# Adding the masked similarity to the scaled rows on VectorE, in place of an identity product on TensorE, in two of four batches

## The chip, the cores and the metric

One core of a Trainium2 chip runs the whole program: attention adjacency, layer norm, routing, a shared feed-forward layer and sixteen experts. The metric is the device time of one execution in microseconds; the median of three runs is compared. TensorE is called PE in the profile (PEld are its weight loads), VectorE DVE, ScalarE ACT, GpSimd POOL, and SyncE, which issues most of the DMAs, SP.

## The reference

Four batches of 512 rows of width 512. What the change touches is the first half:

```python
sim = einsum('bhnd,bhmd->bnm', Q, K) / (sqrt(d) * H)          # 512 x 512 for each batch
threshold = top_k(sim, int(n * 0.3))[0][:, :, -1:]            # k-th largest of each row
A = sigmoid(sim) * (sim >= threshold)
A = (A + swapaxes(A, -1, -2)) * 0.5                           # A plus its transpose
gamma = sigmoid(gamma_raw)
x = x + (1 - gamma) * layernorm(x) + gamma * A
x = x + ffn(layernorm(x))                                     # 16 experts, top 2, and a shared layer
```

With the constants drawn together, a row of the first sum is `x * base_mul + base_add + adj + adj^T`, where `adj` is the masked sigmoid with gamma / 2 in it, and `base_mul`, `base_add` come from the row's mean and variance. `base_add` is added at the very end, with the output.

## The kernel before

The program writes out the order of work of each engine by hand; each engine takes its instructions in that order and waits on counting semaphores. All four batches' rows lie in SBUF as `x_sb[b]`, four tiles of 128 rows by 512 each (`NT` = 4). `GROUP` is 2: batches 0 and 1 go through the threshold search together, then batches 2 and 3. The shared layer works on eight blocks of 256 tokens (block n belongs to batch n // 2), the experts on 256 slots each. Products in fp32 are three products of high and low parts (`three`, L460 to L462).

The stretch that the change touches, from 135 to 163 us:

- *VectorE*: `adjacency(2)` and `adjacency(3)` (L1226) mask the sigmoids into `adj[0]` and `adj[1]`, four instructions each. `scores(0)` (L1234) is one small instruction of the routing of batches 0 and 1. `residual(2)` and `residual(3)` (L1249) make `x_sb = x_sb * base_mul + bank` from PSUM for each of four tiles, with the statistics of a tile (L1243) behind the next tile's instruction, and aggregate them at the end (L1008), which counts `x1_stats` up. Then come `rank(0)` (L1262 on) and `batch_rows_low` (L1360).
- *TensorE*: `turn_adjacency(b)` (L441, L443) fills one bank for each tile i: a product of the identity with `adj`'s tile (512 columns), then four transposes of 128 columns added to it, so that the bank holds `adj + adj^T`. The tiles take turns in two banks, `t0` and `t1`; a tile waits until VectorE has drained the one two before it. The order is `down(2)`, `turn_adjacency(2)`, `turn_adjacency(3)`, the last chunk of `gate_up(3)`, `batch_rows(2, (0, 1))` (L449, transposes of the normed rows `xn`), `down(3)`, and on.
- *ScalarE*: `softplus_part` (L804 to L807, with a table load), `roots(0)` (L812, L813: logarithm and exponential of `score`, which wait for `score_ready`), `result(2)` (L752, `y_sb`), `hidden_high(3, 0)` and `(3, 1)` (L736), `normed(2)` (L700, `xn`, waits for `norm_ready`), `hidden_values(3, 2)` (L720 `silu_g`, with a table load, and L730 `up_u`), `batch_rows_high(2, (0, 1))` (L799, `xT_hi`), `hidden_high(3, 2)`.
- *POOL*: `base(2)`, the products of block 2, `base(3)` (L1523 to L1530, a few instructions on four columns), `add_shared(2)` (L1572, a DMA that waits for `result(2)`), `hidden_product(3, 0)` and `(3, 1)` (L1551), `hidden_low(3, 0)` and `(3, 1)` (L1557, which wait for `hidden_high`), `norm(2)` and `norm(3)` (L1511 to L1543, which wait for `x1_stats`), `hidden_product(3, 2)`, `hidden_low(3, 2)`, `add_shared(3)`.
- *SP*: `store_residual(b)` (the rows to `out`) and `store_rows(b)` (`xn` to `xn_rows`), batch after batch.

`down(3)` on TensorE waits for `hidden_low(3, m)` of each of its three chunks m. After it TensorE goes on with blocks 4 to 7, the gate and the tables of slots, and then with the loop over the experts.

Of the kernel before, what the change touches and what calls it, by code (L numbers as in the profile page):

```python
# [26 lines left out]
ALU = mybir.AluOpType  # L27
# [49 lines left out]
def build(nc, x, ctxT, WqT, WkT, gamma_raw, gateT, gate_b, W1T, W3T, W2T, Ws1T, Ws3T, Ws2T, out):  # L77
    B, N, D = x.shape
    DC = ctxT.shape[1]
    E, _, DK, I = W1T.shape  # L80
    T = B * N
    NT = N // P
# [14 lines left out]
    GROUP = 2  # L97
# [10 lines left out]
    with ExitStack() as ctx:  # L108
        def sb(name, shape, dt=F32):
            return ctx.enter_context(nc.sbuf_tensor(name, shape, dt))  # L110

        def sem(name):
            return ctx.enter_context(nc.semaphore(name))
# [10 lines left out]
        ident = sb("ident", [P, P])  # L124
# [14 lines left out]
        x_sb = [sb(f"x_sb{r}", [P, NT, D]) for r in range(3)]  # L139
# [14 lines left out]
        for r in range(2):  # L154
            for name, shape, parts in (("w1", [P, DK, I], (w1_hi, w1_lo)), ("w3", [P, DK, I], (w3_hi, w3_lo)),
# [12 lines left out]
        adj = [sb("adj0", [P, NT, N]),  # L168
               nc.alloc_sbuf_tensor_at("adj1", [P, NT, N], F32, offset=set0_base + 2 * sim_bytes)]
# [34 lines left out]
        base_mul = sb("base_mul", [P, B, NT])  # L204
# [72 lines left out]
        sim_ready, base_ready = sem("sim_ready"), sem("base_ready")  # L277
        tanh_done = sem("tanh_done")
        sim_stats, std_ready = sem("sim_stats"), sem("std_ready")
        sig_ready, adj_ready = sem("sig_ready"), sem("adj_ready")  # L280
        probe_ready, signs_ready = sem("probe_ready"), sem("signs_ready")
        x_stats, x_moments = sem("x_stats"), sem("x_moments")
        x1_stats, norm_ready = sem("x1_stats"), sem("norm_ready")
        xn_ready, xn_stored = sem("xn_ready"), sem("xn_stored")

# [103 lines left out]
        def _(pe):  # L389
            def take(name):  # L390

                which, k = turns[name]
                if k:
                    pe.wait_ge(drained[which], k)
                return bank[which], filled[which]
# [40 lines left out]
            def turn_adjacency(b):  # L436

                pe.wait_ge(adj_ready, NT * (b + 1))
                for i in range(NT):
                    dst, done = take(("adjT", b, i))  # L440
                    nc.tensor.matmul(dst[:, :], ident[:, :], adj[b % 2][:, i, :], start=True, stop=False)  # L441
                    for j in range(NT):
                        last = nc.tensor.matmul(dst[:, j * P:(j + 1) * P], adj[b % 2][:, j, i * P:(i + 1) * P],  # L443
                                                ident[:, :], start=False, stop=j == NT - 1, is_transpose=True)
                    last.then_inc(done, 1)

            def turn_rows(dst, src):
# [60 lines left out]
            def slot_table(b):  # L508
                pe.wait_ge(hot_ready, b + 1)
                if b == 0:  # L510
                    _, done = take(("table",))
                dst, done = bank["t1"], filled["t1"]
                for k in range(2):
                    for j in range(NT):
                        last = nc.tensor.matmul(dst[:, 0:3 * COLS], row_hot[b % 2][:, k, j, :],  # L515
                                                col_hot[b % 2][:, :, k, j, :], start=(b == k == j == 0),
                                                stop=(b == B - 1 and k == 1 and j == NT - 1))
                last.then_inc(done if b == B - 1 else hot_read, 1)
# [73 lines left out]
            similarity(2)  # L592
            similarity(3)
            turn_adjacency(0)
            batch_rows(0)
            pe.wait_ge(shared_split, 2)
            gate_up(0, 0, 1, range(1))
            turn_adjacency(1)
            gate_up(0, 0, 1, range(1, MI))
            gate(0)  # L600
# [12 lines left out]
            gate_up(3, 1, 1, range(1, 2))  # L613
            down(2, 1)
            turn_adjacency(2)
            turn_adjacency(3)
            gate_up(3, 1, 1, range(2, MI))
# [366 lines left out]
        def _(dve):  # L984
# [14 lines left out]
            def given(name):  # L999
                which, k = turns[name]  # L1000
                dve.wait_ge(filled[which], k + 1)
                return bank[which], drained[which]

            def aggregate(last, mv, raw, done):

                chained(last)
                for j in range(raw.shape[1]):
                    last = nc.vector.bn_aggr(mv[:, j, :], raw[:, j, :])  # L1008
                chained(last)
                dve.sem_inc(done, 1)  # L1010
# [211 lines left out]
            def adjacency(b):  # L1222
                dve.wait_ge(sig_ready, b + 1)
                for j in range(NT):
                    q = NT * (b % GROUP) + j
                    nc.vector.scalar_tensor_tensor(out=adj[b % 2][:, j, :], in0=sim[b][:, j, :], scalar=thr[:, q:q + 1],  # L1226
                                                   in1=adj[b % 2][:, j, :], op0=ALU.is_ge,
                                                   op1=ALU.mult).then_inc(adj_ready, 1)

            def scores(g):  # L1230

                at = slice(Q * g, Q * g + Q)
                dve.wait_ge(soft_ready, g + 1)
                nc.vector.scalar_tensor_tensor(out=score[:, at, :], in0=logit[:, at, :], scalar=1e-30,  # L1234
                                               in1=soft[:, at, :], op0=ALU.max, op1=ALU.add).then_inc(score_ready, 1)

            def residual(b):

                def behind(j):

                    which, k = turns[("adjT", b, j)]
                    dve.wait_ge(drained[which], k + 1)
                    return nc.vector.bn_stats(bn[:, j, :], x_sb[b][:, j, :])  # L1243

                for j in range(NT):
                    if j == 0:
                        dve.wait_ge(base_ready, b + 1)
                    src, free = given(("adjT", b, j))
                    nc.vector.scalar_tensor_tensor(out=x_sb[b][:, j, :], in0=x_sb[b][:, j, :],  # L1249
                                                   scalar=base_mul[:, b, j:j + 1], in1=src[:, :],  # L1250
                                                   op0=ALU.mult, op1=ALU.add).then_inc(free, 1)
                    if j:
                        behind(j - 1)
                aggregate(behind(NT - 1), mv_y[b % GROUP], bn, x1_stats)
# [129 lines left out]
            threshold(0, 0, NT, behind=lambda: x_rows(1))  # L1384
            adjacency(0)
            threshold(0, NT, Q, first=lambda: residual(0), behind=lambda: batch_rows_low(0, (0, 1)))
            adjacency(1)
            batch_rows_low(0, (2, 3))
            sampled(sample(1, range(Q)))
            residual(1)  # L1390
            start(1)
            search(1, 0)
# [3 lines left out]
            threshold(1, 0, Q, second=lambda: batch_rows_low(1, (2, 3)))  # L1396
            adjacency(2)
            adjacency(3)
            scores(0)
            residual(2)  # L1400
            residual(3)
            rank(0, 0, Q)
            batch_rows_low(2, range(NT))
# [5 lines left out]
            dve.wait_ge(xn_stored, 16 * B)  # L1409
            spare_slots(0)  # L1410
            scores(1)
            spare_slots(1)
            rank(1, Q, TILES)
# [284 lines left out]
```

## Time and profile before

| | |
|---|---|
| median of the runs | 463.63 us (463.55 to 463.87, 3 runs) |
| profiled execution, its own time | 462.97 us |
| its span | 461.2 us |
| TensorE busy | 400.4 us, 87% |
| VectorE busy | 295.1 us, 64% |
| ScalarE busy | 270.1 us, 59% |
| POOL busy | 199.5 us, 43% |
| mean granted TensorE clock | 0.943 of 2.4 GHz |

All start times below are microseconds from the start of the span of the profiled execution. Busy shares are means over the whole span; what a change in one stretch is worth is read from that stretch alone. In the rows in order of time, instructions of one line that follow each other are drawn together: "x4" in 2.74 us are four instructions, overlapping a little, from the start of the first to the end of the last. The brackets give the idle time of the engine before the row and what ended it. The granted clock is 1.00 at 2.4 GHz and 0.50 at 1.2 GHz.

### The profile page before, as it was taken

The page shows a single profiled execution, that of the slowest core. Times are in us where ns is not written, and L with a number is a line of the kernel's source. Part 1 is how long each engine was busy: PE and PEld are TensorE (multiplying, and loading weights), DVE is VectorE, ACT ScalarE, POOL GpSimd, SP SyncE. Part 2 cuts the span into 40 slices and gives each one's busy share as a digit, 9 for nine tenths or more (in the row PEclk, how much of TensorE's full clock was granted, in tenths as well). Part 3 has the DMA queues.
Part 4 walks back from the last instruction along what each step waited for, and adds up shares of the span by engine and source line. Part 5 has one row for each costly group of instructions (what it writes and reads, how often), then busy time and mean ns, then how long its engine had stood idle before and what let it go on. Part 6 is the DMA issues. An engine that isn't in the chain of part 4 may idle for free.

```text
span 461.2 us, 7829 instructions
## 1 busy us (share of the span) xinstructions
PE 400.4 (87%) x2724; PEld 349.7 (76%) x2724; DVE 295.1 (64%) x687; ACT 270.1 (59%) x485; POOL 199.5 (43%) x181
## 2 busy tenths in 40 slices
PE   5800567988997999999999999999999999999991
PEld 2200236768984789999999999999999999999990
DVE  0499878989965964984345667556657665665720
ACT  3489656247996563644366566666665666566521
POOL 2122440334064422234726556665555665555222
PEclk9865696999998999999999999999999999999996
DMA  7900074223031752033768998888889888889333
GB/s 226 331 10 1 8 270 186 91 93 46 2 48 11 228 175 44 2 48 45 261 126 243 259 269 220 220 212 232 255 261 249 221 210 235 232 255 270 47 45 45
DMA packets 28811, 71.87 MB, mean 156 GB/s; under 512 B 3344, under 2 KB 3600, under 8 KB 28784
## 3 DMA queue, kind: packets, MB, share of 16 engines
q1 hardware_dynamic: 19440, 50.58, 32.6%
q0 software_dynamic: 9344, 20.98, 24.2%
q8 instruction: 12, 0.20, 0.2%
q14 instruction: 15, 0.12, 0.1%
HBM read 50.57 MB, written 20.97 MB: 155 GB/s over the span
## 4 chain that ended last, share of the span: by engine, by line
PE 70%; ACT 14%; DVE 7%; issue 3%; POOL 3%; DMA 1%; POOLq 0%; SPq 0%; DVEq 0%; ACTq 0%
PE gu_bank L460 13%; PE gu_bank L461 13%; PE gu_bank L462 12%; PE y_bank L460 6%; PE y_bank L461 6%; PE y_bank L462 6%; PE bank_t L449 4%; PE bank_t L433 4%; ACT signs L761 4%; ACT signs L772 3%; DVE x_sb L1249 2%; DVE bn L1243 2%; PE bank_t L441 2%; PE bank_t L515 2%; ACT adj L711 1%
## 5 line engine op out<-in xcount | busy, mean ns | idle before, releaser
L460 PE MATMUL gu_bank<-xT_hi,w_hi 128*128 128x256 f32 (+1 forms) x576 | 163.3, 283 | 0.5 <-ACT up_u L730 0.5
L461 PE MATMUL gu_bank<-xT_lo,w_hi 128*128 128x256 f32 (+1 forms) x576 | 162.5, 282 | 0.0
L462 PE MATMUL gu_bank<-xT_hi,w_lo 128*128 128x256 f32 (+1 forms) x576 | 161.6, 281 | 0.0
L1374 DVE TENSOR_TENSOR w_lo<-w_raw,w_hi 128x1408 fp32r<-128x1408 f32 (+1 forms) x48 | 79.8, 1665 | 47.6 <-ACT w_hi L743 47.6
L1595 POOL DMA_INDIRECT out<-y_sb,slot_token x32 | 68.6, 2143 | 87.0 <-ACT y_sb L970 82.1
L460 PEld LDWEIGHTS gu_bank<-xT_hi,w_hi 128*128 128x128 f32 (+1 forms) x576 | 103.7, 180 | 1.4 <-issue 0.5
L462 PEld LDWEIGHTS gu_bank<-xT_hi,w_lo 128*128 128x128 f32 (+1 forms) x576 | 104.2, 181 | 0.0
L461 PEld LDWEIGHTS gu_bank<-xT_lo,w_hi 128*128 128x128 f32 (+1 forms) x576 | 103.6, 180 | 0.8
L743 ACT ACTIVATE w_hi<-w_raw 128x1408 fp32r<-128x1408 f32 (+1 forms) x51 | 71.8, 1408 | 0.4 <-ACT signs L772 0.2
L720 ACT ACTIVATE silu_g<-gu_bank 128x256 f32<-128x256 f32 (+1 forms) x72 | 27.6, 384 | 64.9 <-PE gu_bank L462 63.9
L460 PE MATMUL y_bank<-w_hi,hidden_hi 128*128 128x512 f32 (+1 forms) x144 | 58.7, 408 | 3.6 <-POOL hidden_lo L1557 3.5
L1583 POOL DMA_INDIRECT xn<-xn_rows,slot_token x32 | 52.1, 1627 | 16.0 <-issue 15.3
L462 PE MATMUL y_bank<-w_hi,hidden_lo 128*128 128x512 f32 (+1 forms) x144 | 56.5, 392 | 0.0
L461 PE MATMUL y_bank<-w_lo,hidden_hi 128*128 128x512 f32 (+1 forms) x144 | 56.4, 392 | 0.0
L736 ACT ACTIVATE hidden_hi<-hidden 128x256 fp32r<-128x256 f32 (+1 forms) x72 | 29.7, 412 | 32.9 <-DVE hidden L1432 21.7
L1360 DVE TENSOR_TENSOR xT_lo<-bank_t,xT_hi 128x512 fp32r<-128x512 f32 x48 | 30.9, 686 | 15.8 <-ACT xT_hi L936 8.8
L433 PE MATMUL bank_t<-ctx_sb,left_sb 128*128 128x512 f32 x32 | 16.5, 670 | 27.8 <-ACTq L716 27.8
L1438 DVE TENSOR_TENSOR hidden_lo<-hidden,hidden_hi 128x256 fp32r<-128x256 f32 (+1 forms) x48 | 20.4, 424 | 30.9 <-ACT hidden_hi L736 30.9
L433 PEld LDWEIGHTS bank_t<-ctx_sb,left_sb 128*128 128x128 f32 x32 | 5.6, 208 | 39.7 <-ACT left_sb L684 30.0
L460 PEld LDWEIGHTS y_bank<-w_hi,hidden_hi 128*128 128x128 f32 (+1 forms) x144 | 27.1, 188 | 10.6 <-POOL hidden_lo L1557 3.6
L970 ACT ACTIVATE y_sb<-y_bank,table 128x512 f32<-128x512 f32 x32 | 21.6, 689 | 22.1 <-PE y_bank L462 22.1
L449 PE MATMUL bank_t<-ident,xn 128*128 128x128 f32 x192 | 26.9, 286 | 7.3 <-ACT xn L700 5.7
(186 smaller groups left out, 599.9 us busy)
## 6 DMA issues: line engine op xcount, KB each, us to landing
w_raw<-in_W1T SPq DMA_DIRECT2D x16, 704.0 KB, 5.4
w_raw<-in_W3T SPq DMA_DIRECT2D x16, 704.0 KB, 6.5
w_raw<-in_W2T SPq DMA_DIRECT2D x16, 512.0 KB, 5.0
x_sb<-in_x SPq DMA_DIRECT2D x4, 1024.0 KB, 6.0
out<-x_sb SPq DMA_DIRECT2D x4, 1024.0 KB, 4.7
xn_rows<-xn SPq DMA_DIRECT2D x4, 1024.0 KB, 4.4
out<-y_sb POOLq DMA_DIRECT2D x8, 512.0 KB, 5.9
w_raw<-in_W2T SPq DMA_DIRECT2D x16, 192.0 KB, 5.5
```

The costliest lines, as they stand in the source:

```text
L433: nc.tensor.matmul(dst[:, :], left_sb[:, b % 2, j * P:(j + 1) * P], ctx_sb[:, b % 2, :], start=True, stop=True).then_inc(done, 1)
L449: last = nc.tensor.transpose(dst[:, c * P:(c + 1) * P], src[:, c * P:(c + 1) * P], ident[:, :])
L460: nc.tensor.matmul(dst, w[0], v[0], start=first, stop=False)
L461: nc.tensor.matmul(dst, w[0], v[1], start=False, stop=False)
L462: return nc.tensor.matmul(dst, w[1], v[0], start=False, stop=last)
L720: nc.scalar.activation(silu_g[0:rows, m, :], gu_bank[m][0:rows, 0:CAP], ACT.Silu).then_inc(silu_ready, 1)
L736: nc.scalar.activation(hidden_hi[0:rows, m, :], hidden[0:rows, m, :], ACT.Copy).then_inc(h_hi_ready, 1)
L743: nc.scalar.activation(hi[:, :, :], raw[:, :, :], ACT.Copy).then_inc(ready, 1)
L1360: nc.vector.tensor_tensor(lo, which[:, :].rearrange("p (c t) -> p c t", c=DK), hi.bitcast(F32), ALU.subtract).then_inc(free, 1)
L1374: nc.vector.tensor_tensor(lo[:, :, :], raw[:, :, :], hi[:, :, :].bitcast(F32), ALU.subtract).then_inc(w_split, 1)
L1583: nc.gpsimd.indirect_dma_start(out=x_slots[r][:, a, :], out_offset=None, in_=xn_rows[:, :], in_offset=bass.IndirectOffsetOnAxis(ap=slot_to ...
L1595: nc.gpsimd.indirect_dma_start(out=out_rows[:, :], out_offset=bass.IndirectOffsetOnAxis(ap=slot_token[:, at:at + 1], axis=0), in_=y_sb[e % ...
```

## The change

For batches 2 and 3 alone:

- `turn_adjacency` leaves the identity product out. The first of the four transposes no longer adds to the bank; each transpose writes its own 128 columns. The bank holds `adj^T`.
- VectorE gets `scaled(b)`: four instructions, `x_sb = x_sb * base_mul + adj`, with both inputs in SBUF. They wait for `base_ready` and for `adj` of the batch, and count `x_scaled`.
- `residual(b)` waits for `x_scaled` and adds the bank to `x_sb`, with a tensor_tensor in place of the scalar_tensor_tensor.
- VectorE's order is now `adjacency(2)`, `adjacency(3)`, `scaled(2)`, `residual(2)`, `scores(0)`, `scaled(3)`, `residual(3)`. Before, `scores(0)` stood ahead of both residuals.

```diff
--- before.py
+++ after.py
@@ -280,6 +280,7 @@
         sig_ready, adj_ready = sem("sig_ready"), sem("adj_ready")
         probe_ready, signs_ready = sem("probe_ready"), sem("signs_ready")
         x_stats, x_moments = sem("x_stats"), sem("x_moments")
+        x_scaled = sem("x_scaled")
         x1_stats, norm_ready = sem("x1_stats"), sem("norm_ready")
         xn_ready, xn_stored = sem("xn_ready"), sem("xn_stored")
 
@@ -438,10 +439,12 @@
                 pe.wait_ge(adj_ready, NT * (b + 1))
                 for i in range(NT):
                     dst, done = take(("adjT", b, i))
-                    nc.tensor.matmul(dst[:, :], ident[:, :], adj[b % 2][:, i, :], start=True, stop=False)
+                    if b < GROUP:
+                        nc.tensor.matmul(dst[:, :], ident[:, :], adj[b % 2][:, i, :], start=True, stop=False)
                     for j in range(NT):
                         last = nc.tensor.matmul(dst[:, j * P:(j + 1) * P], adj[b % 2][:, j, i * P:(i + 1) * P],
-                                                ident[:, :], start=False, stop=j == NT - 1, is_transpose=True)
+                                                ident[:, :], start=b >= GROUP, stop=b >= GROUP or j == NT - 1,
+                                                is_transpose=True)
                     last.then_inc(done, 1)
 
             def turn_rows(dst, src):
@@ -1227,6 +1230,15 @@
                                                    in1=adj[b % 2][:, j, :], op0=ALU.is_ge,
                                                    op1=ALU.mult).then_inc(adj_ready, 1)
 
+            def scaled(b):
+
+                dve.wait_ge(base_ready, b + 1)
+                dve.wait_ge(adj_ready, NT * (b + 1))
+                for j in range(NT):
+                    nc.vector.scalar_tensor_tensor(out=x_sb[b][:, j, :], in0=x_sb[b][:, j, :],
+                                                   scalar=base_mul[:, b, j:j + 1], in1=adj[b % 2][:, j, :],
+                                                   op0=ALU.mult, op1=ALU.add).then_inc(x_scaled, 1)
+
             def scores(g):
 
                 at = slice(Q * g, Q * g + Q)
@@ -1245,10 +1257,16 @@
                 for j in range(NT):
                     if j == 0:
                         dve.wait_ge(base_ready, b + 1)
+                        if b >= GROUP:
+                            dve.wait_ge(x_scaled, NT * (b - GROUP + 1))
                     src, free = given(("adjT", b, j))
-                    nc.vector.scalar_tensor_tensor(out=x_sb[b][:, j, :], in0=x_sb[b][:, j, :],
-                                                   scalar=base_mul[:, b, j:j + 1], in1=src[:, :],
-                                                   op0=ALU.mult, op1=ALU.add).then_inc(free, 1)
+                    if b >= GROUP:
+                        nc.vector.tensor_tensor(x_sb[b][:, j, :], x_sb[b][:, j, :], src[:, :],
+                                                ALU.add).then_inc(free, 1)
+                    else:
+                        nc.vector.scalar_tensor_tensor(out=x_sb[b][:, j, :], in0=x_sb[b][:, j, :],
+                                                       scalar=base_mul[:, b, j:j + 1], in1=src[:, :],
+                                                       op0=ALU.mult, op1=ALU.add).then_inc(free, 1)
                     if j:
                         behind(j - 1)
                 aggregate(behind(NT - 1), mv_y[b % GROUP], bn, x1_stats)
@@ -1396,8 +1414,10 @@
             threshold(1, 0, Q, second=lambda: batch_rows_low(1, (2, 3)))
             adjacency(2)
             adjacency(3)
+            scaled(2)
+            residual(2)
             scores(0)
-            residual(2)
+            scaled(3)
             residual(3)
             rank(0, 0, Q)
             batch_rows_low(2, range(NT))
```

## Rows read from the trace of the kernel before

**Rows 1.** The head of the page.

```profile
span 461.2 us, 7829 instructions
```

**Rows 2.** Busy time: length; PE, PEld, DVE, ACT, POOL us; clock, DMA share, GB/s.

```profile
162.80:449.90 287.10, 287.02 (x2130) 269.08 (x2131) 171.06 (x294) 163.20 (x274) 141.54 (x91) 1.00 0.70 184
```

**Rows 3.** The chain that ended last, around 160 us: start, us, what.

```profile
158.26 0.39 DVE mv_y L1008 x4
...
162.79 0.50 PE y_bank L460
```

**Rows 4.** VectorE in order of time: start, us, instruction, [idle before <-releaser].

```profile
52.86 2.74 DVE L1226 SCALAR_TENSOR_TENSOR adj<-sim,thr,adj 128x512 f32<-128x512 f32 x4 [0.79 <-DVE mv_x L1008]
...
135.84 5.87 DVE L1226 SCALAR_TENSOR_TENSOR adj<-sim,thr,adj 128x512 f32<-128x512 f32 x8 [3.81 <-issue]
144.43 0.29 DVE L1234 SCALAR_TENSOR_TENSOR score<-logit,soft 128x128 f32<-128x128 f32 x1 [2.71 <-ACT soft L807]
144.64 1.40 DVE L1249 SCALAR_TENSOR_TENSOR x_sb<-x_sb,base_mul,bank_t 128x512 f32<-128x512 f32 x2
...
150.68 1.28 DVE L1243 BATCH_NORM_STATS2 bn<-x_sb 128x6 f32<-128x512 f32 x2
152.00 0.38 DVE L1008 BATCH_NORM_AGGREGATE mv_y<-bn 128x2 f32<-128x6 f32 x4
152.58 1.41 DVE L1249 SCALAR_TENSOR_TENSOR x_sb<-x_sb,base_mul,bank_t 128x512 f32<-128x512 f32 x2 [0.21 <-DVE mv_y L1008]
...
163.00 1.29 DVE L1360 TENSOR_TENSOR xT_lo<-bank_t,xT_hi 128x512 fp32r<-128x512 f32 x2
```

**Rows 5.** Waits of VectorE from 141 to 159 us: total us, times, longest.

```profile
DVE x_sb L1249 <- PE bank_t L443: 2.4, 3, 1.0
```

**Rows 6.** ScalarE in order of time.

```profile
144.75 0.31 ACT L812 ACTIVATE rough<-score 128x128 f32<-128x128 f32 x1 [0.36 <-DVE score L1234]
...
145.31 1.25 ACT L752 ACTIVATE y_sb<-y_bank,base_add 128x512 f32<-128x512 f32 x2
...
154.43 2.94 ACT L700 ACTIVATE xn<-x_sb,norm_add,norm_mul 128x512 f32<-128x512 f32 x4 [4.13 <-POOL norm_add L1543]
157.38 1.28 ACT L720 ACT_TABLE_LOAD   x1
159.11 0.38 ACT L720 ACTIVATE silu_g<-gu_bank 96x256 f32<-96x256 f32 x1 [0.44 <-PE gu_bank L462]
...
159.65 1.08 ACT L799 ACTIVATE xT_hi<-bank_t 128x512 fp32r<-128x512 f32 x2
161.51 0.42 ACT L736 ACTIVATE hidden_hi<-hidden 96x256 fp32r<-96x256 f32 x1 [0.77 <-POOL hidden L1551]
```

**Rows 7.** POOL in order of time.

```profile
53.07 1.42 POOL L1512 TENSOR_TENSOR base_a<-base_a,neg_half_power 128x4 f32<-128x4 f32 x1
...
149.70 1.51 POOL L1557 TENSOR_TENSOR hidden_lo<-hidden,hidden_hi 128x256 fp32r<-128x256 f32 x2
152.52 0.19 POOL L1511 TENSOR_SCALAR norm_mul<-mv_y 128x4 f32<-128x4 f32 x1 [1.32 <-DVEq L1010]
```

**Rows 8.** TensorE in order of time.

```profile
140.29 1.02 PE L441 MATMUL bank_t<-adj,ident 128*128 128x512 f32 x2
141.15 0.60 PE L443 MATMUL bank_t<-ident,adj 128*128 128x128 f32 x4
...
156.00 0.36 PE L460 MATMUL gu_bank<-xT_hi,w_hi 128*96 128x256 f32 x1
...
158.91 1.03 PE L449 MATMUL bank_t<-ident,xn 128*128 128x128 f32 x8
```

**Rows 9.** Busy time by stretch, columns as in rows 2.

```profile
94.00:98.00 4.00, 2.39 (x13) 1.75 (x11) 3.79 (x14) 2.79 (x5) 2.80 (x4) 1.00 0.01 4
...
142.00:146.00 4.00, 1.62 (x8) 0.83 (x7) 1.57 (x4) 3.52 (x9) 1.51 (x4) 1.00 0.00 0
146.00:150.00 4.00, 4.00 (x13) 2.39 (x12) 1.99 (x4) 1.10 (x3) 2.86 (x4) 0.57 0.33 33
```

## The prediction

> **What bounds the kernel now.** I read four views in this order. First the head of the page: the profiled execution spans 461.2 us [rows 1]; its own time is 462.97 us, 0.66 below the median of the runs, 463.63. Second, the busy time by stretch: from 162.8 to 449.9 us TensorE is busy for 287.02 of 287.10 us at a granted clock of 1.00, that is at 2.4 GHz [rows 2]. So whatever moves the moment at which TensorE enters that stretch moves the end by as much, one for one; nothing behind it has slack to swallow a delay or to pass on a gain. Third, the chain that ended last, around 162.8: it runs through the last row statistics of batch 3 on VectorE at 158.26 and comes out as TensorE's `down(3)` at 162.79 [rows 3]. That product waits for `hidden_lo` of its third chunk, so this is the door into the stretch. Fourth, the order of time on each engine from 135 to 163 us, to see who holds whom there.
>
> VectorE finishes the eight `adjacency` instructions at 135.84 + 5.87 = 141.71, then stands idle for 2.71 us, until ScalarE has the softplus that `scores(0)` needs; `scores(0)` runs at 144.43, and only then `residual(2)` and `residual(3)` [rows 4]. In these two it waits three times for TensorE's transposed adjacency, 2.4 us in all [rows 5].
>
> The row to see on ScalarE is the square root's logarithm at 144.75: it was released by VectorE's `score` [rows 6]. ScalarE takes its instructions in the order of the code, and `roots(0)` stands ahead of `result(2)`, `hidden_high(3, ...)`, `normed(2)` and `hidden_values(3, 2)`. POOL in turn holds `add_shared(2)`, which needs `result(2)`, ahead of `hidden_product(3, 0)`, `hidden_low(3, 1)` and `norm(2)`. So a late `scores(0)` holds up both engines.
>
> **The change, part by part.** *TensorE.* The identity product of a tile takes 0.86 us (the start at 140.29 to that of the transposes at 141.15 [rows 8]); eight go, 6.9 us of TensorE at that clock. But both banks wait for VectorE in this stretch, and TensorE is not the bound of it. The four transposes that stay take 0.60 us. They are filled again in time: the third tile's bank comes free at about 145.1 and VectorE wants it at 146.2.
>
> *Starting the accumulation with a transpose* instead of a product: no row shows it inside `turn_adjacency`, but the transposes of `xn` at 158.91, eight in 1.03 us, start a bank this way [rows 8]; I take no cost, bounds 0 and 0.1 us for a bank.
>
> *VectorE, added.* Eight scalar_tensor_tensor with both inputs in SBUF. Nearest row: `adjacency`, four in 2.74 us at 52.86 [rows 4], so about 0.66 us from one to the next, 2.65 for a batch. `scaled(2)` fills the idle time before the softplus: 141.71 + 2.65 = 144.36 against 144.43. It is free as long as that idle time lasts. Without that cover it would cost 2.65. `scaled(3)` has no such cover and costs 2.65 on VectorE.
>
> *VectorE, replaced.* In eight places the scalar_tensor_tensor from PSUM (0.75 us, two in 1.40) becomes an addition from PSUM. Nearest row: `xT_lo`, two in 1.29, so 0.61 from one to the next against 0.66 [rows 4]: 0.05 each, 0.4 in all.
>
> *The wait for x_scaled* is VectorE's on its own work. A wait of that kind is 0.21 us ahead of the row at 152.58 [rows 4]; two of them, 0.05 to 0.2 each. Queued behind them is only the residual itself, which needs the same data.
>
> *scores(0) moved behind residual(2).* This decides. It issues one VectorE instruction and no transfer. `residual(2)` can start at about 144.4. It has four additions at 0.61 and four statistics at 0.60 (two in 1.28 [rows 4]), 4.84 us, then a tail of 0.1, the aggregation 0.4 and the 0.2 up to the next instruction. So `scores(0)` starts at about 149.95 instead of 144.43, 5.5 us later. (With TensorE as slow as it was there, up to 150.6; with the waits at their low end, 149.7.)
>
> From the start of `scores(0)` everything queued behind it is work, not waiting:
> - to the end of `hidden_low(3, 1)` on POOL: 149.70 + 1.51 - 144.43 = 6.78 us [rows 7]; it holds `rough`, the two `y_sb`, the DMA issue, two products, two `hidden_hi`;
> - `norm(2)`, from 152.52 to the first `xn` at 154.43: 1.91 [rows 6, 7], and 0.05 to reach it. Before, it waited for the statistics; now they are long there;
> - four `xn`: 2.94, and the table load behind them: 1.29 [rows 6];
> - from `silu` to the end of `xT_hi`, 159.11 to 160.73, less 0.02 of overlap: 1.60; before, `silu` had waited 0.44 for TensorE, now TensorE is ahead [rows 6];
> - from `hidden_hi` at 161.51 to TensorE at 162.79: 1.28 [rows 3, 6].
>
> Sum 6.78 + 1.96 + 2.94 + 1.29 + 1.60 + 1.28 = 15.85, so TensorE takes up `down(3)`'s third chunk at 149.95 + 15.85 = 165.8, not 162.79: **3.0 us later**. Bounds of the sum: 2.2 (the two products on POOL without VectorE beside them, the waits at their low end) to 3.8 (`scores(0)` at 150.6).
>
> *What this covers.* The other arm: `scaled(3)` starts at about 150.2, `residual(3)` ends near 158.2 to 158.7, where it ended before (158.64). `norm(3)` follows at once and is done near 160.6; `hidden_product(3, 2)` now waits for ScalarE instead. TensorE leaves the last transposes near 155.5 (before 156.00 [rows 8]) and has `gate_up(3)`'s last chunk, `xn`'s first two tiles (ready near 160.2) and the first two chunks of `down(3)` to do before 165.8; even at 1.2 GHz until 161 it is through by about 165. On SP's queue `xn_rows` of batch 2 goes out some 5 us later and the store of batch 3 behind it; their readers come later than the 3 us.
>
> **A rule weighed.** Beside POOL's small operations of `base(1)`, one at 53.07 taking 1.42 us, VectorE's four at 52.86 took 2.74, no longer than four at their usual spacing [rows 4, 7]; in the eight at 135.84 one was stretched, by some 0.5 us (5.87 against 0.75 + 7 x 0.66). The Trainium skill, SBUF — State Buffer, section "Who interferes with whom", says that a VectorE instruction with two SBUF inputs and a GpSimd one that reads SBUF exclude each other, and the later one waits to the end of the other. By that rule `scaled(2)`, which lies beside `base(3)`'s operations, would wait too. The small operations of rows 7 show VectorE not waiting; the stretched one is the most that I allow, 0.5 us on `scores(0)`, 467.1 us.
>
> **Rivals.**
> 1. *A second stall of the clock.* While TensorE waits for `hidden_lo`, from about 164 to 165.8, its clock may fall. In 142 to 146 TensorE mostly waited (1.62 us busy), and over the next 4 us the granted clock was 0.57, so 4 x 0.43 = 1.7 us of full clock were lost. Around a shorter pause, in 94 to 98, it stayed at 1.00 [rows 9]. The new pause lies between these two. Price 1.7: 468.3 us.
> 2. *VectorE and POOL hold each other up* in `scaled(2)`: 0.5, 467.1 us.
> 3. *The table load costs more than its row.* It is on the path now. It began as the `xn` ended and `silu` ran 0.44 us after its end [rows 6], so the row shows no further cost. The Trainium skill, ScalarE: Activation LUTs, section "What ACT_TABLE_LOAD costs", adds a drain of about 1.38 us to a switch. By that figure, an estimate, 468.0 us.
> 4. *Not slower: the cover holds.* If `scores(0)` were done by 162.79 - 15.85 = 146.9, the other arm would decide: VectorE pays 8 x 0.66 = 5.3 and gets back 2.71 + 2.4 of waiting and 0.4 of shorter additions, 5.5. That gives 463.2 to 463.7, no change. For it: ScalarE is idle for 4.1 us before `xn` at 154.43 [rows 6]. Against it: the 5.5 us of delay are eight VectorE instructions of 0.6 that can't be made shorter, and 146.9 lies before the fourth is through.
> 5. *The freed TensorE time counts:* if VectorE's waits for TensorE and its idle time went without `scaled(3)` taking their place, up to 2.4 us faster, 461.2. Only where `scaled(3)` costs nothing, and no row shows a free place for it.
>
> **How the numbers follow.** Forecast 463.63 + 3.0 = 466.6 us (465.97 for the profiled execution), its own range 465.8 to 467.4: 0.70. Rival 1: 0.13. Rival 2: 0.05. Rival 3: 0.03. Rival 4: 0.07. Rival 5: 0.02. The range 465.4 to 468.6 takes in the first four and leaves out 0.09 and some of the edges. A measurement of this kernel tells 0.2% (0.93 us) from no change. Slower by more: 0.70 + 0.13 + 0.05 + 0.03 = 0.91; within: 0.07; faster: 0.02.
>
> **What would show it.** Right: `score` on VectorE near 150, `rough` on ScalarE released by it after some 5.5 us of idleness, POOL idle before the `out` transfer for some 9 us, `xn` of batch 2 near 158.7, TensorE waiting for `hidden_lo` until about 165.8, and all behind it moved by 3. Each wrong step has its row: scaled(2) ending later than 144.4 (rival 2), a clock below 1.00 after 166 (rival 1), a pause behind the table load (rival 3). If `xn` of batch 2 comes at 158.7 and TensorE's `down(3)` is still at 162.8, my account of who waits is wrong.

## The result

The changed kernel takes 467.61 us (median of five, 467.01 to 469.14), before 463.76 beside it: these medians differ by 3.85 us. The ratio on record is 1.0097, interval 1.0081 to 1.0113, which makes 4.5 us. The direction and the mechanism were forecast; 467.61 lies inside the stated range, 465.4 to 468.6, and 0.2 above the forecast's own, 465.8 to 467.4. The likeliest time, 466.6, was too low by 1. What was short in the profiled execution is the first rival, the second fall of TensorE's clock. In the profiled execution (468.11 us, span 466.3) all of this stretch begins 1.36 us later than in that of before: `adjacency(2)` at 137.20 instead of 135.84. So times are compared by their distance from there.

VectorE of the changed kernel in order of time, the lines that answer to [rows 4]:

```profile
137.20 5.87 DVE L1229 SCALAR_TENSOR_TENSOR adj<-sim,thr,adj 128x512 f32<-128x512 f32 x8 [3.92 <-issue]
143.00 2.73 DVE L1238 SCALAR_TENSOR_TENSOR x_sb<-x_sb,base_mul,adj 128x512 f32<-128x512 f32 x4
145.82 1.28 DVE L1264 TENSOR_TENSOR x_sb<-x_sb,bank_t 128x512 f32<-128x512 f32 x2
...
150.82 0.38 DVE L1011 BATCH_NORM_AGGREGATE mv_y<-bn 128x2 f32<-128x6 f32 x4
151.35 0.29 DVE L1246 SCALAR_TENSOR_TENSOR score<-logit,soft 128x128 f32<-128x128 f32 x1
151.56 2.73 DVE L1238 SCALAR_TENSOR_TENSOR x_sb<-x_sb,base_mul,adj 128x512 f32<-128x512 f32 x4
```

No idle time is left here: `scaled(2)` fills the place of the 2.71 us, and the aggregation at 150.82 comes sooner than before's 152.00, though all began later. But `score` comes 14.15 us after the first `adjacency`, where it was 8.59. Its delay is 5.56 us; 5.5 was forecast.

ScalarE, as [rows 6]:

```profile
151.67 0.31 ACT L815 ACTIVATE rough<-score 128x128 f32<-128x128 f32 x1 [6.04 <-DVE score L1246]
...
152.23 1.25 ACT L755 ACTIVATE y_sb<-y_bank,base_add 128x512 f32<-128x512 f32 x2
...
160.12 2.93 ACT L703 ACTIVATE xn<-x_sb,norm_add,norm_mul 128x512 f32<-128x512 f32 x4 [2.90 <-POOL norm_add L1563]
163.07 1.28 ACT L723 ACT_TABLE_LOAD   x1
164.37 0.38 ACT L723 ACTIVATE silu_g<-gu_bank 96x256 f32<-96x256 f32 x1
...
165.86 0.42 ACT L739 ACTIVATE hidden_hi<-hidden 96x256 fp32r<-96x256 f32 x1
```

The bracket of the first line shows the queue: 6.04 us in which ScalarE waits for `score`, against 0.36 before, with `y_sb`, which needs nothing of it, behind. `silu` waited 0.44 for TensorE before and waits for nothing now.

POOL, as [rows 7]; `base(3)` and then what waits for `y_sb`:

```profile
143.22 1.40 POOL L1532 TENSOR_TENSOR base_a<-base_a,neg_half_power 128x4 f32<-128x4 f32 x1
144.72 1.06 POOL L1547 TENSOR_SCALAR base_a<-base_a,gamma_c 128x4 f32<-128x4 f32 x1
...
154.06 1.26 POOL L1592 DMA_DIRECT2D out<-y_sb  x1 [7.84 <-ACT y_sb L755]
...
156.61 1.52 POOL L1577 TENSOR_TENSOR hidden_lo<-hidden,hidden_hi 128x256 fp32r<-128x256 f32 x2
158.22 0.19 POOL L1531 TENSOR_SCALAR norm_mul<-mv_y 128x4 f32<-128x4 f32 x1
```

POOL is idle for 7.84 us ahead of the transfer (3.45 before; some 9 was forecast, but `base(3)` ends 1.2 us later here), and `norm(2)` at 158.22 follows `hidden_low` at once; in [rows 7] it had waited 1.32 us for the statistics. (The two lines of `base(3)`, 1.02 and 0.27 us before, are stretched beside `scaled(2)`; what they make is not needed until `scaled(3)` at 151.56.)

TensorE, as [rows 3, 8], and its busy time by stretch behind that (columns as in [rows 2]):

```profile
146.56 4.20 PE L445 MATMUL bank_t<-ident,adj 128*128 128x128 f32 x16 [4.00 <-DVE x_sb L1264]
155.13 1.97 PE L445 MATMUL bank_t<-ident,adj 128*128 128x128 f32 x8 [4.36 <-DVE x_sb L1264]
...
167.14 0.50 PE L463 MATMUL y_bank<-w_hi,hidden_hi 96*128 96x512 f32 x1 [2.03 <-POOL hidden_lo L1577]
```

```profile
162.00:168.00 6.00, 3.97 (x20) 2.99 (x19) 3.34 (x27) 4.26 (x8) 1.45 (x3) 1.00 0.69 253
168.00:172.00 4.00, 4.00 (x20) 3.66 (x19) 1.11 (x2) 1.72 (x3) 0.00 (x0) 0.57 0.41 149
```

The third chunk of `down(3)` starts 29.94 us after the first `adjacency`, where it was 26.95: 2.99 later. TensorE has waited 2.03 us for `hidden_lo`. Right behind, for 168 to 172, the granted clock is 0.57, so 4 x 0.43 = 1.7 us of full clock are gone. The chain's last product is another reading of that, before and after:

```profile
449.48 0.25 PE y_bank L462
```

```profile
454.97 0.25 PE y_bank L465
```

From the third chunk to there it was 286.69 us and is 287.83: 1.14 more. At first the fall costs more than that. The next transposes but one, before and after, show it:

```profile
168.01 1.03 PE L449 MATMUL bank_t<-ident,xn 128*128 128x128 f32 x8
```

```profile
173.99 1.04 PE L452 MATMUL bank_t<-ident,xn 128*128 128x128 f32 x8
```

They come 5.22 us behind the third chunk before and 6.85 after, 1.63 later, so 0.5 us of this is taken up again further on. The two profiled executions differ by 468.11 - 462.97 = 5.14 = 1.36 (start) + 2.99 + 1.14 - 0.35 (a shorter end behind the last product).

### The profile page after: what moved, and what is told of

The parts are those of the page before. It is cut to its first block, busy times and chain, and to the rows that moved or that the text cites. A ratio compares the mean times of both kernels' runs of the same rounds, so it can differ in the third digit from the quotient of the medians.

```text
span 466.3 us, 7807 instructions
## 1 busy us (share of the span) xinstructions
PE 397.5 (85%) x2708; PEld 350.4 (75%) x2708; DVE 299.6 (64%) x695; ACT 269.9 (58%) x485; POOL 200.2 (43%) x181
## 4 chain that ended last, share of the span: by engine, by line
PE 62%; DVE 2%; POOL 2%; ACT 2%; issue 1%; POOLq 0%; ACTq 0%; DVEq 0%
PE gu_bank L463 12%; PE gu_bank L464 12%; PE gu_bank L465 12%; PE y_bank L463 6%; PE y_bank L465 6%; PE y_bank L464 6%; PE bank_t L452 4%; PE bank_t L518 2%; DVE x_sb L1238 1%; DVE x_sb L1264 1%; DVE bn L1255 1%; POOL hidden_lo L1577 0%; POOL hidden L1571 0%; POOLq L108 0%; ACT xn L703 0%
## 5 line engine op out<-in xcount | busy, mean ns | idle before, releaser
L1592 POOL DMA_DIRECT2D out<-y_sb x8 | 10.3, 1286 | 58.1 <-ACT y_sb L755 32.8
L452 PE MATMUL bank_t<-ident,xn 128*128 128x128 f32 x192 | 27.9, 292 | 7.8 <-ACT xn L703 6.2
```

What stands on the lines that cost most here:

```text
L452: last = nc.tensor.transpose(dst[:, c * P:(c + 1) * P], src[:, c * P:(c + 1) * P], ident[:, :])
```

## The experiments

The theory: `scores(0)`, moved behind `residual(2)`, holds ScalarE's queue at `roots(0)` and POOL's behind it, and TensorE's third chunk of `down(3)` comes 3 us later. The rivals: VectorE's added instructions cost; a late score costs by itself; TensorE's clock costs. The table has each run's ratio to before and, from its profiled execution, the distance from the first `adjacency` to that third chunk. The two need not move together: the ratio also carries how early the stretch begins and what lies behind the chunk.

| run | ratio (interval) | distance, us |
|---|---|---|
| before | 1 | 26.95 |
| changed | 1.0097 (1.0081 to 1.0113) | 29.94 |
| e10, changed again | 1.0094 (1.0077 to 1.0111) | 29.95 |
| e1, scores first | 1.0053 (1.0033 to 1.0073) | 28.74 |
| e2, before with scores late | 1.0051 (1.0035 to 1.0068) | 28.48 |
| e4, roots late | 1.0014 (1.0003 to 1.0026) | 26.74 |
| e3, batch 2 only | 0.9977 (0.9962 to 0.9993) | 24.85 |
| e6, TensorE busy in the wait | 1.0071 (1.0051 to 1.0091) | 29.89 |
| e7, seven products beside (profiled: one of its four longest) | 1.0031 (1.0009 to 1.0053) | 29.94 |
| e8, eleven products beside | 1.0039 (1.0021 to 1.0057) | 27.44 |
| e5, before, scores and roots late | 0.9964 (0.9948 to 0.9980) | 24.68 |
| e9, e5 with scores further back | 0.9931 (0.9909 to 0.9953) | 23.43 |

**e2: the moved line alone.**

```diff
 # kernel before, VectorE
-            scores(0)
             residual(2)
+            scores(0)
             residual(3)
```

> The kernel before with one line moved: scores(0) behind residual(2). No scaled, no transposes changed. Theory (the queue): residual(2) starts at about 141.8, the softplus no longer holds it, but with its waits for TensorE it ends near 149.3, so score comes some 5 us later than before, and 15.85 us behind it TensorE's third chunk of down(3), near 165.2: 466.0 us (465.4 to 466.8), nearly as slow as the whole change. Rival (VectorE's added instructions cost): none are added and the idle 2.7 us are filled, so 460.9 to 463.7 us.

Measured: 465.61 us, ratio 1.0051, with no scaled instruction and every identity product in its place. ScalarE waits for `score` here too:

```profile
149.48 0.31 ACT L812 ACTIVATE rough<-score 128x128 f32<-128x128 f32 x1 [4.12 <-DVE score L1234]
...
157.96 2.93 ACT L700 ACTIVATE xn<-x_sb,norm_add,norm_mul 128x512 f32<-128x512 f32 x4 [2.91 <-POOL norm_add L1543]
```

So about half of the whole cost, 1.53 of 2.99 us by the distance and 2.4 of 4.5 by the ratio, comes from one instruction of 0.29 us moved past a residual, although `residual(3)` ends sooner than in before (its aggregation 18.31 us after the first `adjacency` instead of 22.42). No added VectorE work is needed for that. In the changed kernel, too, that aggregation comes no later than before, at 22.19.

The size follows from the forecast's sum. In before 26.95 - 8.59 = 18.36 us lie between `score` and the third chunk, of which the queued work needs 15.85, so a delay of 2.51 is covered. Here `score` is 3.84 us late (12.43 against 8.59), which leaves 1.33; in the changed kernel 5.56 - 2.51 = 3.05.

**e4: the same late score, with nothing behind it.**

```diff
 # changed kernel, ScalarE
-            roots(0, slice(0, Q))
             result(2)
             hidden_high(3, 0)
             hidden_high(3, 1)
+            roots(0, slice(0, Q))
```

> The changed kernel with one line moved on ScalarE: roots(0) behind hidden_high(3, 1), so that nothing of block 2 and 3 stands behind it. scores(0) stays late on VectorE, near 150. Theory (the queue): y_sb of block 2 runs right behind the softplus, near 144.5, POOL is through with hidden_low(3, 1) near 150.5, xn of batch 2 comes near 153 to 154, and the time is that of the kernel before within 1 us: 463.2 to 464.6. Rival (a late score costs through what needs the score itself, rank(0) and the routing behind it): 466 to 468 us, as the changed kernel.

Measured: 464.13 us, ratio 1.0014. `score` is as late as in the changed kernel, 14.15 us after the first `adjacency`, and `y_sb` does not wait for it:

```profile
145.64 1.25 ACT L755 ACTIVATE y_sb<-y_bank,base_add 128x512 f32<-128x512 f32 x2
...
151.74 0.31 ACT L815 ACTIVATE rough<-score 128x128 f32<-128x128 f32 x1 [1.11 <-DVE score L1246]
...
154.44 2.93 ACT L703 ACTIVATE xn<-x_sb,norm_add,norm_mul 128x512 f32<-128x512 f32 x4 [2.05 <-POOL norm_add L1563]
157.39 1.28 ACT L723 ACT_TABLE_LOAD   x1
160.57 0.38 ACT L723 ACTIVATE silu_g<-gu_bank 96x256 f32<-96x256 f32 x1 [1.89 <-PE gu_bank L465]
```

The distance is back to 26.74. This one line takes away nearly all of the cost: it is the queue, not the lateness of the score itself. What now ends last is in the last line: `silu` waits 1.89 us for TensorE's `gate_up`.

**e1: the score back in front.**

```diff
 # changed kernel, VectorE
             scaled(2)
-            residual(2)
             scores(0)
+            residual(2)
             scaled(3)
```

> The changed kernel with one line moved: scores(0) goes back ahead of residual(2), behind scaled(2). Theory (the queue): the 3 us come from scores(0) being 5.5 us late, with roots(0) at the head of ScalarE's queue and result(2) behind it at the head of POOL's. Then score is near 144.5 (counted from the start of before's span), y_sb of block 2 near 145.4, xn of batch 2 near 154, and TensorE takes up the third chunk of down(3) between 162.5 and 163.6 (its clock is at 1.2 GHz while it turns batch 3, so gate_up may end up to 0.8 us late): 463.4 to 464.6 us. Rival (VectorE's eight added instructions are what costs): they are all still there, so 466 us or more.

Measured: 465.42 us, ratio 1.0053. Neither expectation holds. The queue is mended: `xn` comes 18.26 us after the first `adjacency` (22.92 in the changed kernel, 18.59 before). Yet only some of the cost is gone, 1.20 of 2.99 us by the distance and about half by the ratio. Two lines show what takes its place, `scaled(3)` on VectorE and `silu` on ScalarE, and the third the clock of the stretch:

```profile
151.33 3.51 DVE L1238 SCALAR_TENSOR_TENSOR x_sb<-x_sb,base_mul,adj 128x512 f32<-128x512 f32 x4 [0.21 <-DVE mv_y L1011]
```

```profile
162.28 0.38 ACT L723 ACTIVATE silu_g<-gu_bank 96x256 f32<-96x256 f32 x1 [2.82 <-PE gu_bank L465]
```

```profile
156.00:158.00 2.00, 2.00 (x11) 2.00 (x10) 1.99 (x4) 2.00 (x4) 0.00 (x0) 0.50 0.00 0
158.00:162.00 4.00, 4.00 (x23) 4.00 (x22) 3.74 (x11) 1.44 (x2) 1.38 (x3) 0.57 0.74 273
```

TensorE's `gate_up(3)` runs at 1.2 GHz up to 161.4, and `silu` waits 2.82 us for it: two turns of transposes alone, with waits of 4.0 and 5.0 us between, have left the clock low since 144.4. And `scaled(3)` takes 3.51 us instead of 2.73: POOL, no longer late, has its `hidden_low` (to 152.30) beside it. In the changed kernel the low clock was there too, up to 158.0, and the queue's delay covered it; `scaled(3)` took 2.73 us there, since `hidden_low` came only at 156.61.

**e7 and e8: products that nobody reads, to keep the clock.**

```diff
 # e1's kernel, TensorE, behind the transposes of a tile (e7: one product, not behind the last tile)
                     last.then_inc(done, 1)
+                    if b >= GROUP:
+                        pe.wait_ge(u_ready, MI * 2 + MI)
+                        for _ in range((1, 1, 1, 1, 1, 5, 0, 0)[NT * (b - GROUP) + i]):
+                            nc.tensor.matmul(gu_bank[MI - 1][:, :], ident[:, :], adj[b % 2][:, i, :], start=True, stop=True)
```

> The run with scores(0) first (ratio 1.0053), with the identity products of batches 2 and 3 put back on TensorE, but behind a tile's transposes and into a bank that nobody reads, seven in all. VectorE's work and the banks' are unchanged. Theory (with the queue mended, what is left is TensorE at 1.2 GHz in the last chunk of gate_up(3), since it does too little in the two turns): the clock is back at 1.00 when gate_up(3) goes on, that chunk takes 2.9 us instead of 5, the third chunk of down(3) comes 1.5 us earlier, ratio 1.0005 to 1.0025. Rival (scaled(3), stretched by POOL's norm(2) from 2.73 to 3.51 us, makes residual(3) late): the ratio stays at 1.004 to 1.0055.

Measured: 464.47 us, ratio 1.0031, eight times from 463.07 to 464.78 and four from 466.76 to 467.76; the profiled one, 467.69, is of the four, and there the clock fell at 156 all the same, and at 1.2 GHz the product behind batch 3's third tile held up the last one by 1.27 us. So neither expectation is borne out. The four have a mean granted clock of 0.938, the eight 0.940 to 0.943, and the median of the eight, 463.93, is 1.001 of before; that they kept the clock is likely but not shown, as none of them was profiled. e8 puts the products where TensorE waits longest.

> The run with scores(0) first (ratio 1.0053) and products that nobody reads on TensorE, eleven here: one behind each tile of batch 2 and the first of batch 3, five behind batch 3's second tile, where the run with seven (ratio 1.0031, two groups of times) still waited 3.8 us and went to 1.2 GHz, and none behind that. Theory (with the queue mended, what is left is TensorE's clock): the granted clock stays at 1.00 from 150 to 165 us, the last chunk of gate_up(3) takes 2.9 us, and the times are one group within 1 us of before: ratio 1.000 to 1.0025. Rival (scaled(3), stretched by POOL, makes residual(3) late, or the added products hold up the tiles): 1.004 or more.

Measured: 464.94 us, ratio 1.0039. The clock is kept, as the stretch shows:

```profile
156.00:160.00 4.00, 3.67 (x30) 3.47 (x31) 4.00 (x8) 3.98 (x5) 0.00 (x0) 1.00 0.17 64
160.00:164.00 4.00, 4.00 (x24) 3.22 (x22) 3.64 (x21) 2.01 (x6) 2.44 (x5) 1.00 1.03 374
```

`gate_up`'s last chunk takes 2.8 us, and the distance falls from 28.74 to 27.44: 1.3 us of e1 were the clock. The 0.5 that is left against before is the stretched `scaled(3)` (3.63 us) and with it `residual(3)`, whose aggregation comes 22.93 us after the first `adjacency` instead of 22.42. But the ratio lies between the two expectations, and it says 1.8 us where the profiled stretch says 0.5. (Of the 1.97 us by which this profiled execution exceeds that of before, 1.68 lie in the start, ahead of `adjacency(2)`.) e1 and e8 overlap in their intervals; what the times add to the stretch is not settled.

**e6 and e10: the second fall of the clock.**

```diff
 # changed kernel, TensorE, down()
                 for m in range(MI):
+                    if isinstance(n, int) and n == 3 and m == MI - 1:
+                        idle, _ = take(("gate", 2))
+                        for _ in range(8):
+                            nc.tensor.matmul(idle[:, :], w2_hi[s][:, 0, 0:P], w2_hi[s][:, 0, :], start=True, stop=True)
                     pe.wait_ge(h_split, MI * n + m + 1)
```

> The changed kernel, with eight products of 512 columns (0.23 us each, some 1.85 in all) that nobody reads added on TensorE ahead of the third chunk of down(3), where it waits 2.03 us for hidden_lo. Theory (3.0 us from the queue, and the rest from a second fall of the clock behind that wait): the third chunk starts when it did, the granted clock stays at 1.00 behind it, and the ratio to before falls from 1.0097 to 1.0065 (1.005 to 1.0078). Rival (the queue alone costs 4 us or more, the clock nothing): the ratio stays near 1.0097 whatever the clock does.

Measured: 466.49 us, ratio 1.0071. TensorE's row at the third chunk, the stretches, and the last product:

```profile
165.78 0.50 PE L463 MATMUL y_bank<-w_hi,hidden_hi 96*128 96x512 f32 x1 [0.21 <-POOL hidden_lo L1581]
```

```profile
160.60:166.60 6.00, 5.79 (x28) 4.48 (x27) 3.36 (x27) 4.29 (x8) 1.50 (x3) 1.00 0.68 252
166.60:170.60 4.00, 4.00 (x33) 3.82 (x32) 1.91 (x4) 2.69 (x5) 0.00 (x0) 1.00 0.41 151
```

```profile
452.48 0.25 PE y_bank L465
```

The chunk starts 29.89 us after the first `adjacency`, as in the changed kernel, so the eight products hid; the wait left is 0.21 us; the clock stays at 1.00; and from there to the last product it is 286.70 us again, 1.13 less than in the changed kernel. For the changed kernel beside it, it was run once more:

> The changed kernel as it is, beside the others on one chip, to set its times against those of the run with eight products in the wait (ratio 1.0071). Theory (3.0 us from the queue in every execution, and up to 1.7 us more from a fall of the clock behind the wait in those in which it falls): ratio 1.008 to 1.0105, times spread over 2 us. Rival (no cost of the clock): ratio 1.0071 or less, as there.

Measured: 467.92 us, ratio 1.0094. Its clock falls behind the wait too (287.76 us to the last product), and the distance is 29.95. The interval overlaps that of e6, so the times alone don't show the cost of the fall; the profiled executions do, 287.83 and 287.76 us with it against 286.69 and 286.70 without. How often it comes is open. Of the ten executions of the changed kernel, the four with a mean granted clock of 0.925 or 0.926, both profiled ones among them, took 468.1 to 469.1 us, and the six with 0.932 to 0.936 took 467.0 to 467.9. Both medians are of the six, and none of those was profiled: whether the clock fell behind the wait there is not shown.

**e3, e5 and e9: what the idle 2.7 us are worth.**

```diff
 # e3: changed kernel; product, transposes and additions changed for batch 2 alone
             scaled(2)
-            residual(2)
             scores(0)
-            scaled(3)
+            residual(2)
             residual(3)
```

> The change for batch 2 alone, with scores(0) ahead of residual(2); batch 3 as before, with the identity product. Theory: scaled(2) hides in the 2.7 us before the softplus, residual(2) no longer waits for TensorE and ends near 150.2 instead of 152.4, residual(3) near 156.3 instead of 158.6, TensorE leaves the transposes 2 us earlier, and the third chunk of down(3) comes near 160.4: 461.3 us (460.8 to 462.4). Rival (what VectorE gains in residual(2) is lost to TensorE at 1.2 GHz in batch 3's tiles, or the door is set by ScalarE's order and not by the residuals): 463 to 464 us.

Measured: 462.52 us, ratio 0.9977. The distance, 24.85 us, is 2.1 shorter than before's; 2.4 was expected. The time is 0.1 above the expectation, and the ratio's gain (1.1 us) is less than the stretch's. The change pays in batch 2, where `scaled` fills idle time; with batch 3 changed too (e1, e8) it costs.

> The kernel before with two lines moved: scores(0) behind residual(2) on VectorE, and roots(0) behind hidden_high(3, 1) on ScalarE. No scaled, identity products as before. Theory (the 2.7 us in which VectorE waits for the softplus are worth having only if nobody queues behind the score): residual(2) starts at about 141.9, residual(3) ends near 154.5, y_sb of block 2 comes near 144.5, xn of batch 2 near 152.5, the third chunk of down(3) near 159.5: 3 us faster than before, 460.2 us (459.6 to 461.4). Rival (the door is set by something else, ScalarE's or POOL's own work): no faster than 463.0.

e5 is e2 with e4's line moved in it too. Measured: 461.97 us, ratio 0.9964, 1.7 us faster rather than 3; the distance is 2.27 shorter than before's. VectorE and POOL show why:

```profile
149.01 0.38 DVE L1008 BATCH_NORM_AGGREGATE mv_y<-bn 128x2 f32<-128x6 f32 x4
149.54 2.12 DVE L1234 SCALAR_TENSOR_TENSOR score<-logit,soft 128x128 f32<-128x128 f32 x1
151.59 1.39 DVE L1249 SCALAR_TENSOR_TENSOR x_sb<-x_sb,base_mul,bank_t 128x512 f32<-128x512 f32 x2
```

```profile
148.29 1.87 POOL L1551 TENSOR_TENSOR hidden<-silu_g,up_u 128x256 f32<-128x256 f32 x2
150.00 1.50 POOL L1557 TENSOR_TENSOR hidden_lo<-hidden,hidden_hi 128x256 fp32r<-128x256 f32 x2
```

`score`, 0.28 or 0.29 us in all other runs, takes 2.12: from its start to 0.16 us after POOL's `hidden_low`. So e9 puts it behind the second tile of `residual(3)`:

```diff
 # e5's kernel, VectorE
             residual(2)
-            scores(0)
             residual(3)
 # in residual(), behind the statistics of the tile before
+                    if b == B - 1 and j == 1:
+                        scores(0)
```

> The run of the kernel before with both lines moved (ratio 0.9964), with scores(0) put behind the first two tiles of residual(3). There score took 2.12 us instead of 0.29, beside POOL's hidden_low. Theory (a VectorE instruction with two inputs in SBUF waits for POOL's two running ones): behind the second tile POOL is through, score takes 0.3 us in a pause that VectorE has anyway, residual(3) ends some 2 us earlier and the third chunk of down(3) comes about 1.2 us earlier: ratio 0.9925 to 0.9955. Rival (something else of that place stretches it, or the door is ScalarE's by now): 0.996 or more.

Measured: 460.37 us, ratio 0.9931, the fastest of all. The third chunk comes 1.25 us earlier than in e5 (23.43 against 24.68); 1.2 was expected. `score` is short again:

```profile
152.02 0.28 DVE L1234 SCALAR_TENSOR_TENSOR score<-logit,soft 128x128 f32<-128x128 f32 x1
```

**e11 and e12: where the start varies.** The kernel before, twice more.

> The kernel before as it is, for a second profiled execution. The stretch up to adjacency(2) is the same code in all kernels here, yet adjacency(2) began at 135.84 us in the profiled execution of before and between 135.89 and 138.13 in those of nine others. Theory (it starts earlier or later from one execution to the next, in every kernel, through the first loads and TensorE's clock in the first 30 us): here between 136 and 138 too, and from adjacency(2) to the third chunk of down(3) again 26.95 us. Rival (the other kernels are slower upstream): near 135.8 again.

> The kernel before as it is, a third profiled execution, for the same question: adjacency(2) between 135.8 and 138 if the start varies from one execution to the next, near 135.8 if only other kernels are late; 26.95 us from there to the third chunk of down(3) in both.

Measured: 463.59 us, ratio 0.9998 (e11), and 463.86 us in the one execution of e12.

Here are VectorE's first `adjacency` and TensorE's third chunk of `down(3)` in the one and in the other:

```profile
136.49 5.88 DVE L1226 SCALAR_TENSOR_TENSOR adj<-sim,thr,adj 128x512 f32<-128x512 f32 x8 [3.73 <-issue]
...
163.44 0.50 PE L460 MATMUL y_bank<-w_hi,hidden_hi 96*128 96x512 f32 x1
```

```profile
137.15 5.88 DVE L1226 SCALAR_TENSOR_TENSOR adj<-sim,thr,adj 128x512 f32<-128x512 f32 x8 [3.82 <-issue]
...
163.85 0.51 PE L460 MATMUL y_bank<-w_hi,hidden_hi 96*128 96x512 f32 x1
```

The stretch starts at 136.49 and 137.15 us in the same kernel (135.84 in the first), and the distance is 26.95 and 26.70. So the start scatters by 1.3 us in before itself, and the distance by 0.25. What makes the start vary is not shown.

## Why the prediction was right, and where it was short

**What decides.** "nothing behind it has slack": from the third chunk of `down(3)` to the last product before needs 286.69 and 286.79 us (e11), e6 286.70. That is right as long as the clock stays up behind the door, and right to 0.5 us only: in the changed kernel the fall cost 1.63 us at first and 1.14 at the end.

**scores(0) moved.** 5.5 us later forecast, 5.56 measured; the additions take 0.60 apart and the statistics as said. `scaled(2)` ends at 145.73, that is 8.53 us after the first `adjacency`, where `score` started at 8.59 before: free, as forecast.

**The chain behind it.** 15.85 us forecast; 167.14 - 151.35 = 15.79 measured. Together 3.0 against 2.99. e2 and e4 show the cause from both sides: the late score alone costs 1.53 us of distance (2.4 by the ratio), and the change with nothing queued behind the score costs none (26.74 against 26.95; 0.6 by the ratio).

**The cover.** TensorE was to leave the transposes near 155.5; it goes on at 156.75, 155.4 with the start taken off. It was to be through by about 165, and its last product ahead of the wait ends at 165.11, 163.75 in before's count. Right, and right that 1.2 GHz could be borne there: the clock was low to 158.0.

**Rival 1, the clock, is where the forecast was short.** It had its place and its price, 1.7 us, but a chance of 0.13 and no part in the forecast. In both profiled executions of the changed kernel the clock fell behind the wait, and cost 1.1 us. e6 took the wait's idleness away and, in its profiled execution, the fall with it. The rows behind the chance are these two of before; the clock did not fall behind the first and fell behind the second:

```profile
96.01 0.47 PE L460 MATMUL y_bank<-w_hi,hidden_hi 128*128 128x512 f32 x1 [1.61 <-POOL hidden_lo L1557]
...
145.43 1.35 PE L441 MATMUL bank_t<-adj,ident 128*128 128x512 f32 x2 [2.38 <-DVE x_sb L1249]
```

The new wait, 2.03 us, lies between them, so nothing in them made a fall as unlikely as 0.13. Nor does the length of a wait settle it: in e5 TensorE waits longer than either, and the granted clock stays at 1.00.

```profile
152.38 1.13 PE L441 MATMUL bank_t<-adj,ident 128*128 128x512 f32 x2 [2.78 <-DVE x_sb L1249]
```

```profile
152.00:156.00 4.00, 3.62 (x20) 2.56 (x21) 3.61 (x7) 2.83 (x6) 1.29 (x3) 1.00 0.80 283
```

3.0 + 1.1 makes 4.1, between the 3.85 us of the medians and the 4.5 of the ratio. It is shown for the profiled executions; how much of it is in the medians is open (e10), and the start alone scatters by 1.3 us (e11 and e12).

**The rule weighed.** `scaled(2)` beside `base(3)` took 2.73 us, as did `scaled(3)` with no compute of POOL beside it; VectorE lost nothing and POOL's small instructions were stretched to 1.40 and 1.06. Rival 2 did not come there, and the sum without it held. But e1, e5 and e8 show the other order: beside POOL's `hidden_low`, VectorE's two-input instructions wait, `score` for 1.8 us. The Trainium skill, SBUF — State Buffer, section "Who interferes with whom", has it that whichever comes second waits the other out; the trace agrees where POOL's instruction is long; behind its small ones VectorE lost nothing that shows.

**Rival 3, the table load:** `silu` starts 0.02 us after its end (164.37 against 163.07 + 1.28), so nothing further is paid. The 1.38 us of the Trainium skill, ScalarE: Activation LUTs, section "What ACT_TABLE_LOAD costs", are not in this trace.

**Rivals 4 and 5.** Neither came. e1 says what rival 4 had left out: with the queue mended the time was not 463.2 to 463.7 but 465.42, for I had left out of the second arm TensorE's clock (1.3 us by e1 against e8) and the stretch of `scaled(3)` beside POOL (0.5 in e8). Taking products off TensorE was counted as free; it is not where they would have kept the clock up. Rival 5's "no row shows a free place" for `scaled(3)` was right, and e3, without it, is faster.

## What to carry to other kernels

Before an instruction is moved on one engine, look up who waits for its result and what stands behind that wait in the waiter's queue; here 0.29 us of work held two engines for 5.6 us, and moving the waiter back (e4) brought the distance back to that of before. Idle time on an engine is worth filling only with work that doesn't push back what others queue for. Taking work off a TensorE that waits anyway can cost its clock (1.3 us of e1), and so can a wait that a held-up queue makes for it (1.1 us in the changed kernel).

## What the runs showed of the hardware

- TensorE, left with transposes alone and waits of 4 us, stayed at 1.2 GHz from 144.4 to 158.0 us in the changed kernel and to 161.4 in e1; with eleven products added in the waits (e8) the granted clock was 1.00 from 146 to 164 us.
- A wait of 2.03 us was followed by a fall of the clock in both profiled executions of the changed kernel, which cost 1.14 and 1.07 us; with 0.21 us of waiting left there was none (e6). A wait of 2.78 us in e5 was not followed by one.
- A VectorE instruction of 0.29 us with both inputs in SBUF took 2.12 beside POOL's products (e5), while POOL's small instructions on four columns left the four of `scaled(2)` at 2.73 us and were themselves stretched, one from 0.27 to 1.06 us.
